# Masked queries and two key copies in place of spread projections, with a new work order, in a two-layer attention and expert kernel

## The chip, the cores and the metric

The kernel runs on one Trainium2 chip, the same program on 8 cores, each with 2 of the 16 batch entries. A time is that of the slowest core, in device microseconds, the median of several runs. Stages are read from one profiled execution of the slowest core.

## The reference

Two layers, each with a cross-attention block and a mixture of 8 experts of which each token uses 2, both added to a stream x of 16 x 128 tokens of width 128.

```python
x = x + _L0_xcond_ref(_layernorm(x), ctx, ctx, tau, delta, ...)   # 16 heads of 8 numbers
x = x + _L0_ffn_ref(_layernorm(x), ...)                           # 8 experts, width 512, relu, 2 of 8
x = x + _L1_xcond_ref(_layernorm(x), ctx, ctx, tau, delta, ...)
x = x + _L1_ffn_ref(_layernorm(x), ...)                           # gelu, softmax gate, 2 of 8
# attention
scores = einsum(q, k) * tau + delta;  a = softmax(scores / sqrt(8));  out = einsum(a, v) @ Wo.T + bo
```

The keys and values of both layers come from ctx, which no layer changes.

## The kernel before, in words

All matmuls are fp32 and stand in the profile as two instructions each. Every engine has its order written out by hand. TensorE's is the string ORDER, in pieces named kind:layer,batch,...: key0 and key1 (key projections of the layers), value, q (query projection, in two halves), A (scores, tokens by keys, for the maxima), mT (turning the maxima), B (scores again, transposed, with each token's maximum taken off), PV (probabilities by values), pT and oT (turning results), wo (output projection), xT1 and xT2 (turning the normalised stream), lg, gT, gb (router, gates, expert bias), H and Y (first and second product of expert e; a H piece is half an expert's, two fp32 matmuls), and fill:n,bank,id, which runs n matmuls of 128x256 bf16 zeros that nobody reads. An engine waits at a piece until what it needs is there; pieces behind it wait too.

A quadrant of 32 partitions holds one group of a head's 8 rows, one row for the shift (delta) and one for the maximum, so 4 heads are multiplied at a time in the four row quadrants. To get there, ScalarE copies each query and key weight into a spread form with zeros between (`spread`, L449 to L459), and TensorE projects it unit by unit (L327, L334, L354), 4 units of 128 rows for the 16 heads. A matmul places the shift over all units (L317), and VectorE adds it and the key bias to each unit of keys (`keys` L566, `late_keys` L578). Queries are scaled by tau and given their bias by ScalarE (L477, units 0 and 1) and VectorE (L622, units 2 and 3).

VectorE takes the maxima of A (L634, four per batch and layer), adds them to the queries (L641), copies PV results (L647), runs the layer norm statistics (L593 to L605), the router (L676 to L733), the second halves of layer 0's hidden units (L747) and adds each expert's result to the stream (`weigh`, L762). ScalarE takes the exponentials (L491), the other hidden units (L515) and copies. GpSimd sets constants and takes the powers for the layer norm (L283) and for layer 1's router (L287). Batch 0 uses PSUM banks 4 to 7, batch 1 banks 0 to 3. SP's queue loads early, ident_q (unit matrix and the query weight of layer 0), attn_w, late and 16 experts; ScalarE's queue loads ctx_w, shifts and b2. Layer 1's keys and values are projected during layer 0's experts.

## Time and profile before

| | us |
|---|---|
| median of 3 runs (118.49 to 119.08) | 118.5 |
| span of the profiled execution, slowest core | 116.4 |
| spans of the 8 cores | 113.3 to 116.4 |
| TensorE busy | 111.6 |
| VectorE busy | 68.2 |
| ScalarE busy | 51.8 |
| GpSimd busy | 10.7 |

PE stands for TensorE's matmuls, PEld for its weight loads, DVE for VectorE, ACT for ScalarE, POOL for GpSimd, SP for the DMA-issuing engine. L426 is line 426. In a row of a timeline or a group, out<-in are tile names and xN is a count; brackets or the last column hold the idle time ahead and what ended it. A busy TensorE may be running fillers.

### The profile page before, as it was taken

Reading aid. Unit: us, or ns where it says so; the run is one execution under the profiler, and the core shown is the slowest. Engines: PE = TensorE matmul, PEld = TensorE weight load, DVE = VectorE, ACT = ScalarE, POOL = GpSimd, SP = SyncE. Lnnn points to the kernel's source line nnn. Section 1 sums busy time; section 2 is a strip of 40 time slices with the busy share of each in tenths; the row PEclk is TensorE's granted clock in tenths of the full one; section 3 lists DMA queues with packets and bytes.
Section 4 is the critical chain, followed back from the end, with each engine's and each line's share of the span. In section 5 each row is a group of like instructions: output and inputs, shape, how many; then the busy total and the mean of one; then the engine's idle time right before and its main releaser. Section 6 shows DMA issues by size and latency. Waiting matters only on the chain.

```text
span 116.4 us, 2968 instructions; the slowest of 8 cores (113.3 to 116.4 us)
## 1 busy us (share of the span) xinstructions
PE 111.6 (96%) x1123; PEld 96.8 (83%) x1123; DVE 68.2 (59%) x245; ACT 51.8 (44%) x148; POOL 10.7 (9%) x19
## 2 busy tenths in 40 slices
PE   6999999999999999999999999899999999999991
PEld 4498888575889999899886899799867989899991
DVE  6575596736787856857926677855712648322231
ACT  2305233443342422180339322684576652766650
POOL 8320000001010000100000011600000015000000
PEclk9999999999999999999999999999999999999999
DMA  2999999999930000000000000000000000000000
GB/s 47 179 293 307 331 345 307 317 338 348 293 127 0 0 3 6 0 0 0 0 6 0 3 0 6 0 0 0 6 0 0 6 0 0 23 0 6 3 0 23
DMA packets 3345, 9.66 MB, mean 83 GB/s; under 512 B 378, under 2 KB 1154, under 8 KB 3332
## 3 DMA queue, kind: packets, MB, share of 16 engines
q1 hardware_dynamic: 3168, 9.27, 25.4%
q10 hardware_dynamic: 164, 0.21, 0.7%
q8 instruction: 9, 0.15, 0.6%
q14 instruction: 4, 0.03, 0.1%
HBM read 9.34 MB, written 0.13 MB: 81 GB/s over the span
## 4 chain that ended last, share of the span: by engine, by line
PE 85%; DVE 7%; DMA 3%; POOL 1%; issue 1%; ACT 1%; ACTq 0%; DVEq 0%
PE bank L433 24%; PE bank L426 22%; PE bank L313 7%; PE bank L389 5%; PE bank L365 4%; PE bank L380 4%; PE bank L354 4%; PE bank L327 3%; DMA shifts_sb<-shifts 3%; PE bank L395 3%; PE bank L373 2%; POOL expd L287 1%; PE bank L418 1%; PE bank L348 1%; DVE k_tile L583 1%
## 5 line engine op out<-in xcount | busy, mean ns | idle before, releaser
L515 ACT ACTIVATE hidden<-bank,late_sb 128x128 f32<-128x128 f32 x96 | 29.6, 365 | 30.5 <-PE bank L426 30.4
L426 PE MATMUL bank<-xt,w_sb 128*128 128x128 f32 x256 | 38.3, 280 | 0.7 <-ACT hidden L515 0.5
L433 PE MATMUL bank<-w_sb,hidden 128*128 128x128 f32 x256 | 36.2, 278 | 0.0
L426 PEld LDWEIGHTS bank<-xt,w_sb 128*128 128x128 f32 x256 | 32.9, 192 | 2.1 <-ACT hidden L515 0.9
L433 PEld LDWEIGHTS bank<-w_sb,hidden 128*128 128x128 f32 x256 | 32.0, 192 | 0.9 <-issue 0.4
L762 DVE SCALAR_TENSOR_TENSOR early_sb<-bank,gates,early_sb 128x128 f32<-128x128 f32 x32 | 11.2, 351 | 13.1 <-PE bank L433 12.5
L313 PE MATMUL bank<-warm 128*128 128x256 bf16 x87 | 14.1, 300 | 1.1 <-DVE warm L773 1.1
L491 ACT ACTIVATE probs<-bank 128x512 f32<-128x512 f32 x16 | 8.3, 602 | 10.0 <-PE bank L380 10.0
L747 DVE TENSOR_SCALAR hidden<-bank,late_sb 128x128 f32<-128x128 f32 x32 | 9.7, 346 | 4.8 <-PE bank L426 4.5
L634 DVE TENSOR_REDUCE max_cols<-bank 128x4 f32<-128x512 f32 x16 | 9.9, 685 | 4.3 <-PE bank L365 4.3
L313 PEld LDWEIGHTS bank<-warm 128*128 128x128 bf16 x87 | 8.9, 109 | 3.8 <-DVE warm L773 1.1
L283 POOL TENSOR_TENSOR rstd<-var_eps,minus_half 128x1 f32<-128x1 f32 x8 | 4.4, 549 | 81.1 <-DVE var_eps L601 81.1
L389 PE MATMUL bank<-probs,v_sb 128*32 128x128 f32 x128 | 6.6, 284 | 0.0
L647 DVE COPY heads_t<-bank 128x128 f32<-128x128 f32 x12 | 3.5, 288 | 4.3 <-PE bank L389 4.1
L477 ACT ACTIVATE q_tile<-bank,q_bias,tau_sc 128x128 f32<-128x128 f32 x8 | 3.2, 454 | 3.4 <-PE bank L354 3.4
L354 PE MATMUL bank<-xt,spread_sb 128*128 128x128 f32 x32 | 4.7, 294 | 0.0
L380 PE MATMUL bank<-q_max,k_tile 32*128 32x128 f32 x128 | 4.6, 279 | 0.1
L365 PE MATMUL bank<-k_tile,q_tile 32*128 32x128 f32 x128 | 4.7, 283 | 0.0
L395 PE MATMUL bank<-ident_sb,heads_t 128*128 128x128 f32 x16 | 4.6, 306 | 0.0
L354 PEld LDWEIGHTS bank<-xt,spread_sb 128*128 128x128 f32 x32 | 4.3, 209 | 0.3
L365 PEld LDWEIGHTS bank<-k_tile,q_tile 32*128 32x128 f32 x128 | 3.9, 186 | 0.7 <-issue 0.4
L389 PEld LDWEIGHTS bank<-probs,v_sb 128*32 128x32 f32 x128 | 2.6, 108 | 2.3 <-issue 0.8
(86 smaller groups left out, 100.6 us busy)
## 6 DMA issues: line engine op xcount, KB each, us to landing
w_sb<-experts SPq DMA_DIRECT2D x16, 512.0 KB, 14.6
attn_w_sb<-attn_w SPq DMA_DIRECT2D x1, 384.0 KB, 6.2
ctx_sb<-ctx_w ACTq DMA_DIRECT2D x1, 192.0 KB, 4.0
...
shifts_sb<-shifts ACTq DMA_DIRECT2D x1, 5.1 KB
```

The lines of the kernel that those rows point to most:

```text
L313: pe.matmul(bank[piece[2]][:, 0:T], warm[:, 0:P], warm[:, :], start=True, stop=True)
L354: last = pe.matmul(bank_of(piece)[:, columns(n)], spread_unit(layer, "q", 2 * half + n), xt[:, b, :], start=True, stop=True)
L365: last = pe.matmul(bank[first_bank(b) + u][:, columns(j)], q_tile[quadrant(u), b, j, :], k_tile[quadrant(u), layer, b, j, :], start=True, ...
L380: last = pe.matmul(bank[first_bank(b) + u][:, columns(j)], k_tile[quadrant(u), layer, b, j, :], q_max[quadrant(u), b, j, :], start=True, s ...
L389: last = pe.matmul(bank_of(piece)[quadrant(j), 0:P], v_sb[:, layer, b, HG * j + u, :], probs[:, b, u, columns(j)], start=True, stop=True)
L426: last = pe.matmul(bank_of(piece)[:, columns(n)], w_sb[:, layer, e, columns(2 * half + n)], xt2[:, b, :], start=True, stop=True)
L433: last = pe.matmul(y_of(layer, b, e), hidden_of(layer, b, e)[:, c, :], w_sb[:, layer, e, FF + c * P:FF + (c + 1) * P], start=c == 0, stop= ...
L491: act.activation(probs[:, b, u, :], bank[n][:, :], ACT.Exp).then_inc(reading(("B", layer, b, 0), n), 1)
L515: ins = act.activation(hidden_of(layer, b, e)[:, c, :], bank_of(piece)[:, columns(n)], (ACT.Relu, ACT.Gelu)[layer], bias=late_sb[:, C_B1 + ...
L634: dve.tensor_reduce(max_cols[:, b, :, at], bank[n][:, :].rearrange("p (j s) -> p j s", s=P), AX.X, ALU.max, negate=True)\
L747: ins = dve.tensor_scalar(hidden_of(layer, b, e)[:, c, :], bank_of(piece)[:, columns(n)], late_sb[:, C_B1 + m:C_B1 + m + 1], 0.0, ALU.add, ...
L762: dve.scalar_tensor_tensor(out=X[:, b, :], in0=y_of(layer, b, e), scalar=gates[:, b, e:e + 1], in1=X[:, b, :], op0=ALU.mult, op1=ALU.add). ...
```

## The change

- Queries are projected once per half piece, without spreading: all 16 heads in their own rows, head 4u+j in quadrant u, slot j. ScalarE and VectorE make four masked copies of them, each keeping one slot j (`q_scale` is tau times a mask, `q_bias` puts the constant of the shift row in a slot that the mask left empty).
- Keys are projected twice, not four times: copy 0 gives up two rows of slot 3 for the shift and maximum rows (used with slots 0 to 2), copy 1 two rows of slot 0 (used with slot 3). Shift, bias and ones come by a first matmul into the same PSUM bank (`placed`), 128 rows deep, of which two are not zero; so the rest of `shifts_sb` is set to zero by VectorE and GpSimd, and ScalarE issues the DMA of the shift rows after waiting for both. ScalarE copies the keys out of PSUM. The spread tiles, their copies and VectorE's key additions go.
- GpSimd makes the unit matrix (memset and affine_select); the second DMA of SP's queue is now batch 1's part of x and the query weight of layer 0. ctx_w grows by 128 columns, attn_w too, early shrinks by 135.
- All orders are new: batch 0 goes first; layer 1's keys and values are projected between the scores of layer 0's batches; pieces of layer 0's batch 1 attention go between expert pieces of batch 0; 37 fillers stand in ORDER, 87 before. ScalarE's hand-set load of the Gelu table behind batch 1's exponentials of layer 1 moves to the end of its order.

```diff
-ROW_SHIFT, ROW_MAX = HD, HD + 1
+HEAD_OF = tuple(0 if j < HG - 1 else 1 for j in range(HG))
+SHIFT_ROWS = (HROWS - HD, 0)
+MAX_ROWS = (HROWS - HD + 1, 1)
+MAX_W = (HG - 1) * P + MAX_ROWS[0] - MAX_ROWS[1] + P
...
-ATTN_W = ((0, "v"), (1, "k"), (1, "v"), (0, "o"), (1, "q"), (1, "o"))
+ATTN_W = ((0, "v"), (1, "k0"), (1, "k1"), (1, "v"), (0, "o"), (1, "q"), (1, "o"))
...
-fill:15,7,0 shift:0 key0:0,0 key0:0,1 key0:1,0 xT1:0,0 key0:1,1 fill:1,1,1 q:0,0,0 q:0,0,1 xT1:0,1 rows:0 fill:5,3,2 A:0,0
-q:0,1,0 q:0,1,1 value:0 fill:12,3,3 mT:0,0,0 mT:0,0,1 fill:3,7,4 A:0,1 B:0,0,0 B:0,0,1 fill:8,0,5 PV:0,0,0 fill:2,2,6 PV:0,0,1
-mT:0,1,0 pT:0,0,0 PV:0,0,2 mT:0,1,1 PV:0,0,3 pT:0,0,1 pT:0,0,2 fill:3,6,7 pT:0,0,3 B:0,1,0 B:0,1,1 oT:0,0 fill:6,4,8 wo:0,0
-PV:0,1,0 PV:0,1,1 fill:2,5,9 pT:0,1,0 PV:0,1,2 pT:0,1,1 PV:0,1,3 fill:1,5,10 pT:0,1,2 fill:2,5,11 pT:0,1,3 fill:2,3,12 xT2:0,0
-fill:4,3,13 oT:0,1 lg:0,0 H:0,0,0,0 wo:0,1 H:0,0,0,1 key1:0 H:0,0,1,0 Y:0,0,0,0 H:0,0,1,1 Y:0,0,0,1 H:0,0,2,0 xT2:0,1 Y:0,0,1,0
...
+fill:13,7,0 rows:0 fill:1,7,1 key0:0,0 fill:1,7,2 xT1:0,0 key0:1,0 fill:1,7,3 q:0,0,0 xT1:0,1 q:0,0,1 key0:0,1 key0:1,1 value:0
+A:0,0 q:0,1,0 value:1 q:0,1,1 key1:0 key1:1 mT:0,0,0 mT:0,0,1 A:0,1 B:0,0,0 fill:1,0,4 B:0,0,1 fill:6,0,5 PV:0,0,0 PV:0,0,1
+mT:0,1,0 pT:0,0,0 PV:0,0,2 PV:0,0,3 mT:0,1,1 pT:0,0,1 pT:0,0,2 pT:0,0,3 B:0,1,0 oT:0,0 B:0,1,1 wo:0,0 fill:2,7,6 PV:0,1,0 PV:0,1,1
+PV:0,1,2 pT:0,1,0 PV:0,1,3 pT:0,1,1 xT2:0,0 pT:0,1,2 pT:0,1,3 H:0,0,0,0 lg:0,0 H:0,0,0,1 oT:0,1 H:0,0,1,0 Y:0,0,0,0 H:0,0,1,1
+Y:0,0,0,1 H:0,0,2,0 Y:0,0,1,0 H:0,0,2,1 wo:0,1 H:0,0,3,0 Y:0,0,1,1 H:0,0,3,1 Y:0,0,2,0 gT:0,0 H:0,0,4,0 H:0,0,4,1 Y:0,0,2,1
+Y:0,0,3,0 H:0,0,5,0 Y:0,0,3,1 xT2:0,1 H:0,0,5,1 Y:0,0,4,0 H:0,0,6,0 Y:0,0,4,1 Y:0,0,5,0 H:0,0,6,1 lg:0,1 Y:0,0,5,1 gb:0,0
+H:0,0,7,0 H:0,0,7,1 Y:0,0,6,0 H:0,1,0,0 Y:0,0,6,1 Y:0,0,7,0 H:0,1,0,1 Y:0,0,7,1 H:0,1,1,0 Y:0,1,0,0 H:0,1,1,1 H:0,1,2,0 Y:0,1,0,1
...
+            if (layer, name) in ((0, "k0"), (0, "k1")):
+                return ctx_sb[:, T:][:, columns(int(name[1]))]
             if (layer, name) == (0, "q"):
-                return ident_sb[:, I_Q0:I_Q0 + P]
+                return second_sb[:, W_Q0:W_Q0 + P]
             return attn_w_sb[:, columns(ATTN_W.index((layer, name)))]
 
-        def spread_unit(layer, name, j):
-
-            return spread_sb[:, layer, "qk".index(name), HG * j:HG * (j + 1), :].rearrange("p u r -> p (u r)")
+        def placed(layer, place):
+
+            return shifts_sb[:, S_PLACE:][:, columns(2 * layer + place)]
+
+        def max_slice(b, j):
+
+            at = j * P + MAX_ROWS[0] - MAX_ROWS[HEAD_OF[j]]
+            return max_cols[:, b, at:at + P]
...
-            sp.dma_start(ident_sb[:, :], ident_q).then_inc(in_ident, 16)
+            sp.dma_start(second_sb[:, :], second).then_inc(in_second, 16)
...
+            pool.memset(shifts_sb[:, S_ROWS:S_ROWS + N_ROWS], 0.0).then_inc(shifts_zeros, 1)
+            pool.memset(ones_sb[:, :], 1.0).then_inc(pool_step, 1)
             pool.memset(minus_half[:, :], -0.5)
+            pool.wait_ge(pool_step, 1)
+            pool.affine_select(out=ident_sb[:, :], in_=ones_sb[:, :], pattern=[[-1, P]], base=0, channel_multiplier=1,
+                               compare_op=ALU.is_equal, fill=0.0).then_inc(ident_ready, 1)
             pool.memset(euler[:, :], float(np.e)).then_inc(pool_step, 1)
             pool.memset(v_sb[:, :, :, :, :], 0.0).then_inc(pool_step, 1)
-            pool.memset(spread_sb[:, 1, :, :, :], 0.0).then_inc(spread_zeros_late, 1)
-            pool.wait_ge(pool_step, 2)
+            pool.wait_ge(pool_step, 3)
             pool.memset(v_sb[:, :, :, :, ONE_COL:ONE_COL + 1], 1.0).then_inc(v_const_ready, 1)
...
                 elif kind == "key0":
-                    b, half = piece[1:]
-                    pe.wait_ge(spread_ready[0][1], 1)
-                    for n in range(2):
-                        last = pe.matmul(bank_of(piece)[:, columns(n)], spread_unit(0, "k", 2 * half + n), ctx_t[:, tokens(b)],
-                                         start=True, stop=True)
-                    last.then_inc(attn_full, 1)
+                    b, place = piece[1:]
+                    pe.wait_ge(in_shifts, 16)
+                    pe.matmul(bank_of(piece)[:, 0:P], placed(0, place), shifts_sb[:, tokens(b)], start=True, stop=False)
+                    pe.wait_ge(in_ctx, 16)
+                    pe.matmul(bank_of(piece)[:, 0:P], attn_weight(0, f"k{place}"), ctx_t[:, tokens(b)], start=False, stop=True)\
+                      .then_inc(attn_full, 1)
                 elif kind == "key1":
-                    j = piece[1]
-                    if j == 0:
-                        pe.wait_ge(spread_ready[1][1], 1)
-                    pe.matmul(bank[j // 2][:, (j % 2) * T:(j % 2 + 1) * T], spread_unit(1, "k", j), ctx_t, start=True, stop=True)\
+                    place = piece[1]
+                    pe.wait_ge(in_attn_w, 16)
+                    pe.matmul(bank_of(piece)[:, 0:T], placed(1, place), shifts_sb[:, 0:T], start=True, stop=False)
+                    pe.matmul(bank_of(piece)[:, 0:T], attn_weight(1, f"k{place}"), ctx_t, start=False, stop=True)\
                       .then_inc(attn_full, 1)
...
                     layer, b, half = piece[1:]
                     pe.wait_ge(*read_out(("xT1", layer, b)))
-                    pe.wait_ge(spread_ready[layer][0], 1)
-                    for n in range(2):
-                        last = pe.matmul(bank_of(piece)[:, columns(n)], spread_unit(layer, "q", 2 * half + n), xt[:, b, :],
-                                         start=True, stop=True)
-                    last.then_inc(attn_full, 1)
+                    if layer == 0:
+                        pe.wait_ge(in_second, 16)
+                    pe.matmul(bank_of(piece)[:, 0:P], attn_weight(layer, "q"), xt[:, b, :], start=True, stop=True).then_inc(attn_full, 1)
...
-                                             k_tile[quadrant(u), layer, b, j, :], start=True, stop=True)
+                                             k_tile[quadrant(u), layer, HEAD_OF[j], tokens(b)], start=True, stop=True)
...
             act.dma_start(ctx_sb[:, :], ctx_w).then_inc(in_ctx, 16)
-            act.dma_start(shifts_sb[:, :], shifts).then_inc(in_shifts, 16)
+            act.wait_ge(shifts_zeros, 2)
+            act.dma_start(shifts_sb[0:2, :], shifts).then_inc(in_shifts, 16)
             act.dma_start(b2_sb[:, :, :], b2.rearrange("e (a d) -> e a d", a=LAYERS)).then_inc(in_b2, 16)
 
-            def spread(layer, name):
...
-                act.activation(spread_sb[:, layer, "qk".index(name), :, 0:HD],
-                               attn_weight(layer, name).rearrange("p (h e) -> p h e", e=HD), ACT.Copy)\
...
+            def keys(b, place):
+                piece = ("key0", b, place)
+                act.wait_ge(*full(piece))
+                act.activation(k_tile[:, 0, place, tokens(b)], bank_of(piece)[:, 0:P], ACT.Copy).then_inc(reading(piece), 1)
+
+            def late_keys(place):
+                piece = ("key1", place)
+                act.wait_ge(*full(piece))
+                act.activation(k_tile[:, 1, place, :], bank_of(piece)[:, 0:T], ACT.Copy).then_inc(reading(piece), 1)
...
                 for j in range(2):
-                    ins = act.activation(q_tile[:, b, j, :], bank_of(piece)[:, columns(j)], ACT.Identity,
-                                         scale=tau_sc[:, b:b + 1], bias=q_bias[:, b, layer, j:j + 1])
+                    ins = act.activation(q_tile[:, b, j, :], bank_of(piece)[:, 0:P], ACT.Identity,
+                                         scale=q_scale[:, b, j:j + 1], bias=q_bias[:, b, layer, j:j + 1])
...
+            rows_everywhere(); keys(0, 0); turned(0, 0); turned(0, 1); queries(0, 0); keys(0, 1); keys(1, 0); keys(1, 1); values(0)
+            queries(0, 1); late_keys(0); values(1); late_keys(1); exponential(0, 0, 0); exponential(0, 0, 1); exponential(0, 0, 2)
+            exponential(0, 0, 3); heads(0, 0, 3); exponential(0, 1, 0); exponential(0, 1, 1); exponential(0, 1, 2); exponential(0, 1, 3)
...
+            exponential(1, 1, 1); exponential(1, 1, 2); exponential(1, 1, 3); heads(1, 1, 3); hidden_units(1, 0, 5, 0)
...
+            hidden_units(1, 1, 7, 1); load_table(ACT.Gelu, 2)
...
-            def shift_rows():
-                dve.wait_ge(*full(("shift", 0)))
-                dve.tensor_copy(shift_tile[:, :], bank_of(("shift", 0))[:, 0:T]).then_inc(reading(("shift", 0)), 1)
-
-            def keys(b, j):
-                piece = ("key0", b, j // 2)
-                if j % 2 == 0:
-                    dve.wait_ge(*full(piece))
-                if (b, j) == (0, 0):
-                    dve.wait_ge(*read_out(("shift", 0)))
-                ins = dve.scalar_tensor_tensor(out=k_tile[:, 0, b, j, :], in0=bank_of(piece)[:, columns(j % 2)],
-                                               scalar=early_sb[:, E_BK + j:E_BK + j + 1], in1=shift_tile[:, tokens(b)],
-                                               op0=ALU.add, op1=ALU.add)
-                if j % 2:
-                    ins.then_inc(reading(piece), 1)
-
...
             def statistics(layer, k, b):
                 if b in x_last:
                     dve.wait_ge(*x_last[b])
-                stepped["statistics", b] = mark(dve.bn_stats(stats[:, b, :], X[:, b, :]))
+                elif b:
+                    dve.wait_ge(in_second, 16)
...
+            def query_scales(b):
+                stepped["scales", b] = mark(dve.tensor_scalar(q_scale[:, b, :], q_mask, early_sb[:, E_TAU + b:E_TAU + b + 1], SCALE,
+                                                              ALU.mult, ALU.mult))
+
+            def query_biases(b):
+                dve.wait_ge(dve_step, stepped["scales", b])
+                for layer in range(LAYERS):
+                    dve.scalar_tensor_tensor(out=q_bias[:, b, layer, :], in0=q_scale[:, b, :],
+                                             scalar=early_sb[:, E_BQ + layer:E_BQ + layer + 1], in1=q_one,
                                              op0=ALU.mult, op1=ALU.add).then_inc(q_bias_ready, 1)
...
+            dve.memset(shifts_sb[:, 0:S_ROWS], 0.0).then_inc(shifts_zeros, 1)
+            stepped["max_cols"] = mark(dve.memset(max_cols[:, :, :], 0.0))
             dve.wait_ge(in_early, 16)
-            statistics(0, 0, 0); statistics(0, 0, 1); aggregate(0, 0, 0); aggregate(0, 0, 1); guard_variance(0, 0, 0)
-            guard_variance(0, 0, 1); query_biases(); shift_rows(); keys(0, 0); normalise(0, 0, 0); keys(0, 1); keys(0, 2)
-            normalise(0, 0, 1); keys(0, 3); keys(1, 0); keys(1, 2); keys(1, 1); keys(1, 3); queries(0, 0); add_attention_bias(0, 0)
-            add_attention_bias(0, 1); maximum(0, 0, 0); maximum(0, 0, 1); maximum(0, 0, 2); maximum(0, 0, 3); queries(0, 1)
+            query_scales(1); statistics(0, 0, 0); aggregate(0, 0, 0); guard_variance(0, 0, 0); query_biases(1); statistics(0, 0, 1)
+            aggregate(0, 0, 1); normalise(0, 0, 0); guard_variance(0, 0, 1); query_scales(0); query_biases(0); add_attention_bias(0, 0)
+            normalise(0, 0, 1); queries(0, 0); maximum(0, 0, 0); maximum(0, 0, 1); maximum(0, 0, 2); maximum(0, 0, 3); queries(0, 1)
             queries_with_maxima(0, 0, 0); queries_with_maxima(0, 0, 1); maximum(0, 1, 0); maximum(0, 1, 1); maximum(0, 1, 2)
...
+            maximum(0, 1, 3); heads(0, 0, 0); heads(0, 0, 1); heads(0, 0, 2); queries_with_maxima(0, 1, 0); queries_with_maxima(0, 1, 1)
+            denominators(0, 0); softmax_end(0, 0); turned_heads(0, 0); add_to_stream("wo", 0, 0); statistics(0, 1, 0)
...
+def kept(place, along):
+
+    out = np.array(along, np.float32)
+    r = np.arange(P) % HROWS
+    out[..., (r == SHIFT_ROWS[place]) | (r == MAX_ROWS[place])] = 0.0
+    return out
+
+
+def places(bias):
+
+    r = np.arange(P) % HROWS
+    rows = []
+    for place in range(2):
+        ones = kept(place, bias)
+        ones[r == MAX_ROWS[place]] = 1.0
+        rows.append(np.stack([(r == SHIFT_ROWS[place]).astype(np.float32), ones]))
+    return np.concatenate(rows, 1)
```

## Rows read from the trace of the kernel before

**Rows 1.** The head of the page and its busy time of TensorE.

```profile
span 116.4 us, 2968 instructions; the slowest of 8 cores (113.3 to 116.4 us)
...
PE 111.6 (96%) x1123; PEld 96.8 (83%) x1123; DVE 68.2 (59%) x245; ACT 51.8 (44%) x148; POOL 10.7 (9%) x19
```

**Rows 2.** Timeline (start us, us, engine line), TensorE, core 5 (the slowest), prologue.

```profile
1.06 3.38 PE L313 MATMUL bank<-warm 128*128 128x256 bf16 x15 [1.06 <-DVE warm L773]
4.64 1.21 PE L317 MATMUL bank<-shifts_sb 2*128 2x256 f32 x2 [0.20 <-DMA shifts_sb<-shifts]
5.78 2.93 PE L327 MATMUL bank<-ctx_sb,spread_sb 128*128 128x128 f32 x12
...
9.78 1.37 PE L354 MATMUL bank<-xt,spread_sb 128*128 128x128 f32 x8
...
12.48 1.17 PE L365 MATMUL bank<-k_tile,q_tile 32*128 32x128 f32 x32
```

**Rows 3.** The same timeline, TensorE, core 3 (the shortest).

```profile
4.11 0.69 PE L317 MATMUL bank<-shifts_sb 2*128 2x256 f32 x2
...
9.33 1.17 PE L365 MATMUL bank<-k_tile,q_tile 32*128 32x128 f32 x32
```

**Rows 4.** Chain of waits in order of time (start, us, what), stage 2.

```profile
15.19 1.31 PE bank L313 x12
...
19.32 0.98 PE bank L313 x8
...
23.70 1.10 PE bank L380 x32
...
27.83 0.36 PE bank L389 x8
```

**Rows 5.** Timeline, stage 2: maxima, two sets of exponentials, first expert matmul.

```profile
13.72 2.49 DVE L634 TENSOR_REDUCE max_cols<-bank 128x4 f32<-128x512 f32 x4 [0.87 <-PE bank L365]
...
19.39 2.07 ACT L491 ACTIVATE probs<-bank 128x512 f32<-128x512 f32 x4 [3.78 <-PE bank L380]
...
24.87 2.07 ACT L491 ACTIVATE probs<-bank 128x512 f32<-128x512 f32 x4 [1.63 <-PE bank L380]
...
30.02 0.69 PE L426 MATMUL bank<-xt,w_sb 128*128 128x128 f32 x4
```

**Rows 6.** Windows: length, PE, PEld, DVE, ACT, POOL busy, granted clock, DMA.

```profile
12.47:30.01 17.54, 17.54 (x273) 13.03 (x273) 11.64 (x32) 6.16 (x14) 0.55 (x1) 1.00 1.00 330
30.01:114.20 84.19, 82.86 (x802) 75.31 (x801) 48.79 (x188) 41.69 (x124) 6.00 (x7) 1.00 0.04 13
```

**Rows 7.** Timeline, TensorE: two real gaps in stage 3.

```profile
73.92 0.71 PE L426 MATMUL bank<-xt,w_sb 128*128 128x128 f32 x4 [0.27 <-ACT hidden L515]
...
75.25 0.30 PE L348 MATMUL bank<-ident_sb,xn 128*128 128x128 f32 x1 [0.17 <-DVE xn L605]
```

**Rows 8.** Groups by line and form: queries, layer 1's keys, table loads.

```profile
L354 PE MATMUL bank<-xt,spread_sb 128*128 128x128 f32 x32 | 4.7, 294 | 0.0
...
L524 ACT ACT_TABLE_LOAD x3 | 3.8, 1283 | 0.1
...
L334 PE MATMUL bank<-ctx_sb,spread_sb 128*128 128x256 f32 x8 | 2.1, 380 | 0.0
```

**Rows 9.** Groups by line and form: powers and memsets.

```profile
L287 POOL TENSOR_TENSOR expd<-euler,shifted 128x8 f32<-128x8 f32 x2 | 3.3, 1647 | 5.8 <-DVE shifted L700 5.8
...
L291 POOL MEMSET v_sb<- 128x2048 f32 x1 | 1.8, 1804 | 0.0
...
L774 DVE MEMSET spread_sb<- 128x1024 f32 x1 | 0.9, 912 | 0.2 <-issue 0.2
```

**Rows 10.** DMA issues by line: KB each, us to landing.

```profile
attn_w_sb<-attn_w SPq DMA_DIRECT2D x1, 384.0 KB, 6.2
ctx_sb<-ctx_w ACTq DMA_DIRECT2D x1, 192.0 KB, 4.0
```

**Rows 11.** Timeline, GpSimd: the first two powers.

```profile
5.41 1.07 POOL L283 TENSOR_TENSOR rstd<-var_eps,minus_half 128x1 f32<-128x1 f32 x2 [1.75 <-DVE var_eps L601]
```

279 lines of the change are left out of this document (118 added, 161 removed).

## The prediction

> **What bounds the kernel now.** I read the busy table first, then the spans of the cores, the timelines by engine, and the chain of waits. The profiled execution has a span of 116.4 us, and TensorE is busy for 111.6 us of it [rows 1]; the timed median is 118.5 us, so 2.1 us lie outside the span. That 96% is not all useful: TensorE runs 87 filler matmuls (`warm` by `warm`) that nobody reads.
>
> The cores tell where the slowest one loses. Core 3 is the shortest, 113.3 us, core 5 the longest, 116.4 us [rows 1]. On core 5 the first score matmuls (piece A:0,0) start at 12.48 us [rows 2], on core 3 at 9.33 us [rows 3]: 3.15 us apart, and the spans are 3.1 us apart. So everything behind A:0,0 takes the same time on all cores, and the spread is made ahead of it. There the difference is TensorE's clock: the 15 opening fillers take 3.38 us on core 5, 0.225 us each [rows 2], and 12 later ones take 1.31 us, 0.109 us each [rows 4]; these are the 1.2 and the 2.4 GHz level. On core 3 the pair of matmuls behind the fillers takes 0.69 us [rows 3], on core 5 1.21 us [rows 2]: core 3 was already up, core 5 stays down through the key projections (12 in 2.93 us, ahead of which TensorE sat idle) and is up during the query projections.
>
> I cut the span in three. Prologue: 0 to 12.48. Stage 2, attention of layer 0: 12.48 to 30.02, the first expert matmul [rows 5]. Stage 3, all else. In stage 2 the granted clock is 1.00 and TensorE is called busy for 17.54 of 17.54 us [rows 6], but the chain of waits goes through fillers: 45 of them, about 4.9 us by 0.109 each; the two largest stand in [rows 4]. This stage is bound by what the fillers cover: VectorE's maxima (four in 2.49 us), ScalarE's exponentials (four in 2.07 us, twice) [rows 5]. In stage 3 TensorE itself is the bound: 82.86 of 84.19 us [rows 6], with real gaps only here and there, of 0.2 to 0.3 us [rows 7], and 21 fillers (2.3 us).
>
> **Stage 3, the safest term.** Only work taken off TensorE counts here. (a) Queries: four pieces lie in this stage, of 4 instructions each before, of 2 after. Their 16 instructions are half of the query group's 32 [rows 8]; in the steady stretch an instruction of 128 fp32 columns takes what a filler takes, 0.11 us (4 key or query instructions 0.45), so 8 fewer are 0.9 us. (b) Layer 1's keys: 8 instructions of 256 columns [rows 8], twice the columns of a query's, so 0.22 each, 1.75 us, and its values, 4 of 0.112, 0.45 us, move to stage 2: 2.2 us off. The new key pieces are four fp32 matmuls as before (two placements, two projections), so nothing is saved there, only moved. (c) Fillers 21 to 12: 1.0 us. (d) One transpose and the first router product come in from stage 2: +0.25 us. Sum 3.9 us off. The four key additions that leave VectorE here hold TensorE up once, by a gap like those of [rows 7]; I set that against new ones. The remaining gaps I leave as they are, since I followed the new order through experts 0 to 7 of batch 0: VectorE's router and its hidden halves stay within 0.3 us of TensorE at three places (first Y:0,0,2,0, which waits for weigh(0,0,0); H:0,1,2,1; A:1,0), about what the old order has. On ScalarE the Gelu table, loaded by hand right behind batch 1's exponentials, is now loaded behind the heads copy, ahead of hidden_units(1,0,5,0): 1.28 us [rows 8], while TensorE has Y, H, transposes and the output projection to do, some 3 us, before it needs that piece; without them it would cost the 1.3. Bounds: 2 us less (no gaps), 2 us more.
>
> **Stage 2.** Counted from A:0,0 (+0). A ends at +1.1, the four maxima at +3.7 in both kernels [rows 5], then the maxima are turned. The old order puts 12 fillers there; the new one has a query piece, layer 1's values, a query piece and two key pieces: 0.22+0.45+0.22+0.89+0.89 = 2.7 us, ending at +3.8. So (b) above is hidden altogether; were the maxima not there, it would cost its 2.2 us again. ScalarE's added copies (keys, 0.28 to 0.39 each by its like) end at about +4.4, just ahead of A:0,1. A:0,1 and both halves of B end at +6.7 in place of +6.8, as VectorE's second query scaling and maxima additions pace them as before, and the four exponentials run from +6.9 in both. Behind them the new order takes PV pieces without fillers between, turns batch 1's maxima when they end (+8.3), and has B:0,1 over at +11.8, not +12.3 [rows 4]. Then four exponentials (2.07), the last PV piece done at +14.5 (old: +15.7 [rows 4]), a heads copy, a transpose and the copy of the turned stream, each about 0.3: first expert matmul at +15.4, where the old order has +17.54 [rows 5]. The old one waits behind oT:0,1 and lg; the new one does these later. Gain 2.1 us. Bounds: 0.5 (the exponentials pace it anyway and only B's part is won) and 2.6.
>
> **Prologue.** Removed: the spread copies, shift matmul and shift copy, VectorE's eight key additions (each ahead of a wait). Kept in number: TensorE's key matmuls. Queries halved. Added: the shift rows come by a DMA that ScalarE issues only after two memsets. The DVE one is 768 columns where the first of before has 1024 in 0.91 us [rows 9], so it ends at about 1.85; issue is thus 0.8 us later than before. Behind that wait on ScalarE lie b2's DMA, the table load and the copies, the first of which is due at 6 us, so only the shift rows themselves are late. They landed at 4.6 [rows 2], behind ctx's packets on the same queue, which grow from 192 to 256 KB [rows 10]; I take 4.9, bounds 4.6 and 5.5. TensorE's fillers (13) end at 3.95, so it idles up to there for about 1 us. From 4.9 the pieces to A:0,0 are: rows, 3 fillers, 4 key pieces, 2 transposes, 2 query pieces, values; at 1.2 GHz 1.25+0.65+3.8+0.4+0.95+0.95 = 8.0 us, at 2.4 GHz 4.2 us. On core 5 the clock came up some 4 us after its last idle stretch (5.8 to about 10) [rows 2]; the same here puts 4.3 us at the low level, then 1.9 to 2.4 us: A:0,0 at 11.6. Query scaling and the key copy on ScalarE allow 11.2. On SP's queue the attention weights grow from 384 to 448 KB; they took 6.2 us [rows 10], land at about 8, and are wanted at 10.5 (values); late and the experts behind them come 0.2 us later, the first expert wanted at 27 us. Bounds: 9.4 (up at once, as on core 3) and 13.3 (never up). Gain 0.9 us.
>
> GpSimd now makes the unit matrix with affine_select, which no row shows. It must be through with that, 264+128 memset columns, two small ones and v_sb (1.80 us [rows 9]) when the first deviation is wanted at 5.41 us [rows 11]: 3.4 us without it, so 2.0 us are free, and 0.8 more because batch 0's transpose comes only at 7.5. Lower bound: a memset's rate (1.80 us for 2048 columns), 0.1 us. Upper: the rate of the power, (1.65-0.54)/7 = 0.16 us an element [rows 9, 11], 20 us for 128. It compares and fills, so it is nearer to the memset; I take under 1 us, hidden.
>
> **Sum.** 116.4 - 3.9 - 2.1 - 0.9 = 109.5 us of span; with 2.1 outside, 111.6 us. Cross-check: 50 fillers fewer, 48 of them at 0.109, are 5.2 us, and eight query matmul pairs 0.9 to 1.8 us.
>
> **The rivals.**
> (1) Less comes over: stage 2 gives 0.5 only, and stage 3 keeps new waits of about 1.5 us in place of the fillers that were dropped. For it: the exponentials and maxima are untouched, and fillers do not cost where the wait is real. 111.6+1.6+1.5 = 114.7.
> (2) More: all cores' clocks up early (A:0,0 at 9.4) or no gaps in stage 3: 109.4.
> (3) The fillers were holding the clock up. Stage 2 has 9 instead of 45, and its waits of 0.2 to 0.5 us are now empty. If TensorE ran stage 2 at 1.2 GHz, some 8 of its 15.4 us, which are TensorE's own on the path, double, and the prologue stays low to 13.3: 111.6+8+1.7 = 121.3. It decides from 7 us of full-rate work done at half rate. Against it: no idle gap of mine is longer than the one at the foot of the prologue, and the rows show a fall or a late rise only around that one.
> The Trainium skill, page "TensorE: Matmul & The Clock Gate", Part 1, says that the throttled state is the default, which activity releases; by that, a stage stripped of 36 of its 45 fillers speaks for (3), 121.3 against 111.6. The prologue on core 5 agrees with it, and no row of before shows a stretch as thin as the new stage 2.
> (4) affine_select is slow. Each us beyond 2.8 comes on top: slower than before from 9.7 us, 128.8 us by the power's rate.
> The Trainium skill, page "GPSIMD Engine Reference", 2.1, puts about 6 us on the first call of freshly loaded code; by that alone (4) would give 114.8. The first two powers here take 1.07 us together [rows 11], with no such charge.
>
> **How the numbers follow.** Forecast (110 to 113.5) 0.55; (1) 0.22; (2) 0.10; (3) 0.05; (4) 0.05, of which 0.02 slower than before; 0.03 for waits that eat all of it (same). Measurement can tell about 0.5%, 0.6 us, from no change. Faster 0.90, same 0.03, slower 0.07. The range leaves out (3), the slow half of (4) and the tails: 109.0 to 115.0.
>
> **What would show it.** Right: A:0,0 at 11 to 12 us on the slowest core, first expert matmul 15 to 16 us later, and some 80 us from there to the last Y matmul; layer 1's key pieces under the first maxima. Wrong: filler-like spacing of 0.2 us behind A:0,0 (3), TensorE waiting for ident or xn near 7 us (4), H pieces that wait for ScalarE or VectorE more than in [rows 7] (1).

## The result, and the profile after

The changed kernel takes 111.35 us (median of 4 runs, 111.13 to 111.86) against 118.5 us: a ratio of 0.938, 95% interval 0.933 to 0.943. The forecast was 111.6. The total agrees; its three terms do not, and none of the three times named ahead as signs of being right came out: the first scores start at 13.14 us (11 to 12 was named), the first expert matmul 16.4 us later (15 to 16), and the rest takes 77.25 us (some 80). (Here and in the experiments the ratios leave out executions more than 1.5% above the kernel's fastest or with a whole die at a lower clock, seven of e1's nine and four of e10's six among them, so a median can lie above its ratio, and e1 has none.)

The page of the profiled execution (111.13 us), to be held against [rows 1]:

```profile
span 109.4 us, 2822 instructions; the slowest of 8 cores (105.9 to 109.4 us)
...
PE 101.5 (93%) x1055; PEld 90.2 (82%) x1055; DVE 64.9 (59%) x235; ACT 51.8 (47%) x150; POOL 10.7 (10%) x21
```

TensorE does 10 us less, and its idle time has grown. Where, the windows of the slowest core (core 0) tell, cut at A:0,0 and at the first expert matmul as in [rows 6] (columns as there):

```profile
0.00:13.14 13.14, 9.38 (x45) 7.59 (x45) 5.38 (x20) 3.93 (x10) 4.14 (x13) 1.00 0.79 223
13.14:29.53 16.39, 15.32 (x238) 10.77 (x238) 10.70 (x29) 7.21 (x17) 0.55 (x1) 1.00 1.00 336
29.53:109.40 79.87, 76.79 (x774) 71.86 (x774) 48.84 (x187) 40.67 (x123) 6.05 (x7) 1.00 0.05 16
```

To compare kernels I take three lengths from the starts of TensorE's matmuls: prologue (0 to A:0,0, the slowest core's), stage 2 (A:0,0 to the first expert matmul), stage 3 (from there to the start of the last matmul). In these two kernels the last two hardly differ between the cores of a run, so they tell 0.1 us.

| us | rows land, all cores | prologue | stage 2 | stage 3 |
|---|---|---|---|---|
| before | 4.1 to 4.6 | 12.48 | 17.53 to 17.61 | 83.78 to 83.86 |
| after | 5.4 to 7.7 | 13.14 | 16.31 to 16.40 | 77.23 to 77.29 |
| change | | +0.66 | -1.15 | -6.53 |
| forecast | 4.9 | -0.9 | -2.1 | -3.9 |

"Rows land" is the first matmul that uses the shift rows; where TensorE is not idle ahead of it, as on most cores before, the rows may have been there earlier. The three changes add up to the 7.0 us of span (116.4 to 109.4).

The prologue in TensorE's timeline, core 0; it answers to [rows 2]:

```profile
1.11 2.96 PE L322 MATMUL bank<-warm 128*128 128x256 bf16 x13 [1.11 <-DVE warm L753]
6.71 1.25 PE L326 MATMUL bank<-shifts_sb 128*128 128x264 f32 x2 [2.65 <-DMA shifts_sb<-shifts]
...
7.97 0.63 PE L331 MATMUL bank<-shifts_sb 128*128 128x128 f32 x2
...
13.14 1.17 PE L368 MATMUL bank<-k_tile,q_tile 32*128 32x128 f32 x32
```

And core 7, the shortest, which answers to [rows 3]:

```profile
5.74 0.71 PE L326 MATMUL bank<-shifts_sb 128*128 128x264 f32 x2 [1.72 <-DMA shifts_sb<-shifts]
...
9.68 1.17 PE L368 MATMUL bank<-k_tile,q_tile 32*128 32x128 f32 x32
```

On both TensorE waits for the shift rows (2.65 and 1.72 us); on core 7 it is then at the 2.4 GHz level at once, on core 0 it stays at 1.2 GHz (0.21 us for an instruction of 128 columns) almost to A:0,0. (The level is read from the instructions' times: the granted clock of 1.00 in the first of the windows above says nothing of it, as core 0's first clock record starts only at 12.05 us.) What is issued when, timeline of core 0:

```profile
0.78 0.40 ACTq L448 DMA_DIRECT2D ctx_sb<-ctx_w  x1
...
1.16 0.70 DVE L754 MEMSET shifts_sb<- 128x768 f32 x1
...
1.32 0.29 POOL L298 TENSOR_SCALAR_AFFINE_SELECT ident_sb<-ones_sb 128x128 f32<-128x128 f32 x1
...
1.70 0.42 SPq L271 DMA_DIRECT2D attn_w_sb<-attn_w  x1
1.89 0.50 ACTq L450 DMA_DIRECT2D shifts_sb<-shifts  x1
```

In the kernel before (timeline of core 5) the rows went ahead of the attention weights:

```profile
1.17 0.59 ACTq L446 DMA_DIRECT2D shifts_sb<-shifts  x1
...
1.65 0.42 SPq L266 DMA_DIRECT2D attn_w_sb<-attn_w  x1
```

Stage 2, timeline of core 0 (TensorE, and ScalarE's exponentials of batch 0), which answers to [rows 4] and [rows 5]:

```profile
15.23 0.60 PE L338 MATMUL bank<-shifts_sb 128*128 128x256 f32 x2
...
18.80 0.65 PE L383 MATMUL bank<-q_max,k_tile 32*128 32x128 f32 x16
19.82 0.28 PE L322 MATMUL bank<-warm 128*128 128x256 bf16 x1 [0.36 <-DVE max_cols L609]
20.03 0.73 PE L383 MATMUL bank<-q_max,k_tile 32*128 32x128 f32 x16
...
20.82 2.07 ACT L493 ACTIVATE probs<-bank 128x512 f32<-128x512 f32 x4 [3.27 <-PE bank L383]
...
29.53 0.68 PE L429 MATMUL bank<-xt,w_sb 128*128 128x128 f32 x4
```

Layer 1's key pieces (15.23) lie under the first maxima, as forecast. But between the halves of batch 0's B (18.80 and 20.03) one filler waits for a maximum.

In stage 3 the wait of TensorE for ScalarE's hidden units, 0.5 us in all before (one of its two is in [rows 7]), is gone; what is left in the whole span for VectorE and the rows (view of waits, TensorE, core 0: us in total, times, longest):

```profile
PE bank L326 <- DMA shifts_sb<-shifts: 2.6, 1, 2.6
...
PE bank L322 <- DVE max_cols L609: 0.4, 1, 0.4
PE bank L353 <- DVE xn L581: 0.3, 1, 0.3
PE bank L383 <- DVE q_max L617: 0.2, 1, 0.2
```

### The profile page after: what moved, and what is told of

It is laid out like the page before. It is cut to its first block, busy times and chain, and to the rows that moved or that the text cites. A ratio compares the mean times of both kernels' runs of the same rounds, so it can differ in the third digit from the quotient of the medians.

```text
span 109.4 us, 2822 instructions; the slowest of 8 cores (105.9 to 109.4 us)
## 1 busy us (share of the span) xinstructions
PE 101.5 (93%) x1055; PEld 90.2 (82%) x1055; DVE 64.9 (59%) x235; ACT 51.8 (47%) x150; POOL 10.7 (10%) x21
## 4 chain that ended last, share of the span: by engine, by line
PE 85%; DMA 4%; DVE 4%; ACT 2%; issue 1%; POOL 1%
PE bank L429 28%; PE bank L436 26%; DMA shifts_sb<-shifts 4%; PE bank L383 4%; PE bank L368 4%; PE bank L392 3%; PE bank L359 2%; ACT probs L493 2%; PE bank L398 2%; PE bank L322 2%; PE bank L376 2%; PE bank L421 2%; PE bank L331 1%; PE bank L353 1%; PE bank L333 1%
## 5 line engine op out<-in xcount | busy, mean ns | idle before, releaser
L436 PE MATMUL bank<-w_sb,hidden 128*128 128x128 f32 x256 | 37.6, 277 | 0.0
L738 DVE SCALAR_TENSOR_TENSOR second_sb<-bank,gates,second_sb 128x128 f32<-128x128 f32 x16 | 5.6, 347 | 10.6 <-PE bank L436 10.6
L322 PE MATMUL bank<-warm 128*128 128x256 bf16 x37 | 8.0, 337 | 1.5 <-DVE warm L753 1.1
L322 PEld LDWEIGHTS bank<-warm 128*128 128x128 bf16 x37 | 4.2, 119 | 2.9 <-DVE warm L753 1.1
L738 DVE SCALAR_TENSOR_TENSOR early_sb<-bank,gates,early_sb 128x128 f32<-128x128 f32 x16 | 5.5, 346 | 1.7 <-PE bank L436 1.4
L383 PE MATMUL bank<-q_max,k_tile 32*128 32x128 f32 x128 | 5.7, 292 | 0.2 <-DVE q_max L617 0.2
L392 PE MATMUL bank<-probs,v_sb 128*32 128x128 f32 x128 | 5.6, 280 | 0.3
L383 PEld LDWEIGHTS bank<-q_max,k_tile 32*128 32x128 f32 x128 | 4.4, 185 | 1.1 <-DVE q_max L617 0.4
L597 DVE TENSOR_SCALAR q_tile<-bank,q_scale,q_bias 128x128 f32<-128x128 f32 x8 | 2.9, 406 | 3.8 <-PE bank L359 3.8
L479 ACT ACTIVATE q_tile<-bank,q_bias,q_scale 128x128 f32<-128x128 f32 x8 | 3.3, 466 | 1.1 <-PE bank L359 1.1
```

What stands on the lines that cost most here:

```text
L322: pe.matmul(bank[piece[2]][:, 0:T], warm[:, 0:P], warm[:, :], start=True, stop=True)
L383: last = pe.matmul(bank[first_bank(b) + u][:, columns(j)], k_tile[quadrant(u), layer, HEAD_OF[j], tokens(b)], q_max[quadrant(u), b, j, :], ...
L392: last = pe.matmul(bank_of(piece)[quadrant(j), 0:P], v_sb[:, layer, b, HG * u + j, :], probs[:, b, u, columns(j)], start=True, stop=True)
L436: last = pe.matmul(y_of(layer, b, e), hidden_of(layer, b, e)[:, c, :], w_sb[:, layer, e, FF + c * P:FF + (c + 1) * P], start=c == 0, stop= ...
L738: dve.scalar_tensor_tensor(out=X[b], in0=y_of(layer, b, e), scalar=gates[:, b, e:e + 1], in1=X[b], op0=ALU.mult, op1=ALU.add).then_inc(rea ...
```

## The experiments

All edits are to the changed kernel. Ratios are to the kernel before, with 95% intervals; the changed kernel has 0.938.

| kernel | rows land | prologue | stage 2 | stage 3 | median us | ratio |
|---|---|---|---|---|---|---|
| e1 | 4.0 to 4.5 | 14.30 | 16.99 to 20.42 | 77.2 to 77.3 | 117.59 | none |
| e2 | 5.3 to 7.0 | 10.89 | 16.56 to 17.11 | 77.2 | 111.24 | 0.917 to 0.936 |
| e3 | 5.3 to 7.1 | 12.60 | 16.63 to 17.48 | 79.3 to 79.5 | 113.85 | 0.953 to 0.966 |
| e4 | 4.8 to 7.4 | 13.30 | 17.35 to 17.67 | 82.4 to 82.5 | 117.83 | 0.990 to 0.998 |
| e5 | 5.4 to 7.2 | 13.51 | 15.66 to 16.90 | 76.4 to 76.6 | 111.68 | 0.933 to 0.950 |
| e6 | 4.9 to 6.9 | 13.39 | 16.31 to 16.32 | 79.3 to 79.4 | 113.60 | 0.954 to 0.966 |
| e7 | 4.2 to 5.8 | 11.65 | 16.31 to 17.15 | 77.2 to 77.3 | 110.24 | 0.921 to 0.942 |
| e8 | 4.5 to 5.8 | 11.55 | 15.65 to 16.95 | 76.4 to 76.6 | 108.27 | 0.909 to 0.923 |
| e9 | 4.5 to 5.9 | 10.07 | 15.65 to 17.22 | 76.4 to 76.5 | 108.65 | 0.908 to 0.925 |
| e10 | 4.8 to 6.3 | 10.39 | 15.65 to 17.47 | 76.4 to 76.5 | 110.48 | 0.903 to 0.919 |
| e11 | 5.0 to 6.0 | 10.53 | 15.65 to 15.78 | 76.5 to 76.6 | 107.77 | 0.903 to 0.913 |

**e1: the rows without the wait.**

```diff
-        shifts_sb = sb("shifts_sb", [P, N_SHIFTS])
+        shifts_sb = sb("shifts_sb", [2, N_SHIFTS])
...
-            act.wait_ge(shifts_zeros, 2)
-            act.dma_start(shifts_sb[0:2, :], shifts).then_inc(in_shifts, 16)
+            act.dma_start(shifts_sb[:, :], shifts).then_inc(in_shifts, 16)
...
-            pool.memset(shifts_sb[:, S_ROWS:S_ROWS + N_ROWS], 0.0).then_inc(shifts_zeros, 1)
...
-            dve.memset(shifts_sb[:, 0:S_ROWS], 0.0).then_inc(shifts_zeros, 1)
```

> The shift tile has only its two real rows, as before the change: no zeroed rows, so no memsets of it on VectorE and GpSimd and no wait of ScalarE ahead of the transfer. The placements and the rows multiply 2 rows instead of 128. Theory (the transfer is late because ScalarE issues it only after the memsets): the first matmul behind the opening fillers starts at 4.4 to 4.8 us on every core instead of 5.4 to 7.7, A:0,0 on the slowest core at about 11.1 instead of 13.1, stages 2 and 3 stay at 16.4 and 77.25 us, total about 109.3. Rival (the traffic of the larger context and attention transfers makes it late, whenever it is issued): first matmul at 5.5 or later, A:0,0 at 12.5 or later, total above 110.8. Second rival (2-row matmuls between 128-row ones cost TensorE about 0.1 us at each change): stage 2 is longer by some 0.4 us and the gain is cut to match.

TensorE's timeline of the slowest core (core 6):

```profile
4.46 1.24 PE L325 MATMUL bank<-shifts_sb 2*128 2x264 f32 x2 [0.39 <-DMA shifts_sb<-shifts]
...
5.95 0.79 PE L330 MATMUL bank<-shifts_sb 2*128 2x128 f32 x2
6.67 0.80 PE L332 MATMUL bank<-ctx_sb 128*128 128x128 f32 x2
...
14.30 2.09 PE L367 MATMUL bank<-k_tile,q_tile 32*128 32x128 f32 x32
```

The rows land at 4.0 to 4.5, so the lateness comes with the wait; the theory's times do not follow. Six of eight cores run A:0,0 at the lower level (up to 2.09 us; 1.17 at the upper), and the median is 117.59 us (113.85 to 129.5). TensorE is idle for no more than 0.39 us ahead of the rows on any core, so the lower level does not need a long idle stretch; what keeps it here is not shown. Each change between 2-row and 128-row matmuls also costs time: 0.72 us from the placement to the projection here, where two instructions at the lower level take 0.42 in the changed kernel. The Trainium skill, page "TensorEngine Tiling (Array Packing)", Key Properties, says that a change of tiling mode drains TensorE; these rows agree, if a 2-row matmul counts as another mode. The zeroed 128-row tile earns its memsets.

**e2: a bridge of fillers.** `fill:13,7,0` becomes `fill:25,7,0`.

> Only the opening fillers: 25 instead of 13, so that TensorE is busy until about 6.7 us, where the shift rows land on the slowest core. Theory (the prologue is slow because TensorE idles for 2.65 us and then runs at the low level, 0.21 us for an instruction of 128 columns): the matmuls behind the shift rows run at 0.11 us each from the start on most cores, A:0,0 at about 10.5 to 11 on the slowest, total about 109. Rival (the level does not depend on that idle stretch, only the rows' landing counts): A:0,0 as before at 12 to 13.1, total 111.0 to 111.6, and on cores where the rows land at 5.4 us the fillers cost up to 1.3 us.

TensorE's timeline of the core with the latest A:0,0 (core 5):

```profile
1.11 5.42 PE L322 MATMUL bank<-warm 128*128 128x256 bf16 x25 [1.11 <-DVE warm L753]
6.95 0.71 PE L326 MATMUL bank<-shifts_sb 128*128 128x264 f32 x2 [0.42 <-DMA shifts_sb<-shifts]
...
10.89 1.17 PE L368 MATMUL bank<-k_tile,q_tile 32*128 32x128 f32 x32
```

The rows are as late as in the changed kernel, yet all eight cores run the prologue behind them at the upper level: 3.9 us from the rows to A:0,0 instead of the 6.4 of core 0 there. So the late rows cost their lateness and, on core 0, 2.5 us for the level behind them. The fillers both shorten the idle stretch and keep TensorE busy for longer; which of the two raises the level is not told apart. The length of the idle stretch alone does not decide it: in e7 core 7 idles for 1.71 us ahead of the rows and is at the upper level (0.11 us an instruction), while cores 3 to 5 idle for 0.49 to 0.69 us and are at the lower (0.21); in the kernel before, cores 4 and 7 do not idle there and are at the lower. The total is not told apart from the changed kernel's: the intervals overlap, and stage 2 has become longer by 0.2 to 0.7 us, in part by the stall told of from e5 on (0.22 us on three cores, 0.49 on core 7).

**e3: layer 1's keys and values late again.** In TensorE's order `value:1 key1:0 key1:1` go from stage 2 to behind `gb:0,0`; ScalarE's copies likewise.

> Undoes one part: layer 1's key pieces and values go back between the experts of batch 0 and those of batch 1, with ScalarE's copies of them; nothing takes their place under the first maxima. Theory (they are hidden there and cost TensorE 2.2 us in stage 3): stage 2 stays 16.4 us, stage 3 grows from 77.25 to 79.5, total about 113.5. Rival (moved work pushes other work, so the move is worth less): stage 2 gets shorter by 0.5 us or more, or stage 3 grows by 1 us or less; total 112 to 112.7. If the thinner stage 2 also lowers TensorE's clock, stage 2 grows by several us.

```profile
15.95 0.64 PE L376 MATMUL bank<-ident_sb,max_cols 128*128 128x128 f32 x4 [2.06 <-DVE max_cols L609]
16.69 2.05 PE L368 MATMUL bank<-k_tile,q_tile 32*128 32x128 f32 x32
```

Stage 3 grows by 2.2 us, exactly the term. Stage 2 grows too, by 1.1 us on most cores: in the timeline of core 0 TensorE idles for 2.06 us under the maxima, and A:0,1 behind it takes 2.05 us instead of 1.17, at a granted clock of 0.53 (16.69 to 18.74 us).

**e4: the old order behind stage 2.** TensorE, ScalarE, VectorE and GpSimd follow the old lists, without the key and value pieces, from `oT:0,1` and `lg:0,0` on; these two stand just ahead of `H:0,0,0,0`, so stage 2 is 1.0 us longer too.

> The new kernel's arithmetic and its order up to the first expert matmul; from there the old order on TensorE, ScalarE, VectorE and GpSimd, with layer 1's keys and values left out of it (they are done in stage 2) and the 21 old fillers. It shows what the order alone is worth in stage 3. My prediction counted 1.0 us for fillers and 0.25 the other way there, and no change in the waits. Theory (the part of stage 3's 6.5 us that the prediction lacks, 2.6 us, is waits that only the new order avoids): stage 3 about 80.6 to 81.2 us instead of 77.25, total 114.5 to 115. Rival (those waits went because VectorE and ScalarE have less to do, whatever the order): stage 3 about 78 us, total 112.

```profile
49.03 0.30 PE L353 MATMUL bank<-ident_sb,xn 128*128 128x128 f32 x1 [1.39 <-DVE xn L582]
```

Stage 3 is 82.45 us, 5.2 more than in the new order and more than the theory's 81.2. The largest single piece is the one shown, TensorE's wait for layer 1's first `xn` (timeline, core 0): 1.66 us from the last expert matmul's start to this one. In the old kernel three of four key pieces and the values stood just there and covered that wait. So the old order would have kept only 1.3 of the 3.0 us of work taken off stage 3. The rest of the 5.2 us is spread: by the starts of the matmuls PV and pT take as long as in the kernel before (2.85 and 1.49 us, against 2.16 and 1.05 in the new order), and the H pieces, without that wait, 32.1 us (30.4).

**e5: no filler between the halves of B.** `fill:1,0,4`, `fill:1,2,7` and `fill:1,4,11` are taken out.

> Takes out the three single fillers that stand between the two halves of a B piece (fill:1,0,4, fill:1,2,7, fill:1,4,11). The first of them writes bank 0 and so waits until a maximum of batch 1 has read that bank: 0.36 us of idle TensorE behind VectorE's max_cols, with B:0,0,1 queued behind it. Theory (this wait is one reason why stage 2 gave 1.2 us and not 2.1): B:0,0,1 starts 0.8 us earlier against A:0,0, the exponentials too, stage 2 is 15.6 to 16.0 us instead of 16.40, stage 3 0.2 to 0.4 shorter, total 110.2 to 110.7. Rival (the next wait, the heads copies that VectorE does only behind batch 1's maxima, takes all of it): stage 2 stays within 0.15 us of 16.40, total 111 to 111.4.

Timeline of TensorE, core 3:

```profile
18.79 1.10 PE L383 MATMUL bank<-q_max,k_tile 32*128 32x128 f32 x32
...
24.50 0.27 PE L398 MATMUL bank<-ident_sb,heads_t 128*128 128x128 f32 x1 [1.13 <-issue]
```

B runs through; on four cores stage 2 is 15.66 to 15.80 us, on all stage 3 is 0.7 shorter. But on the other four a new stall of up to 1.13 us stands in stage 2, for which the profile names no releaser ("issue"), and the total stays.

**e6: e3 with fillers in the empty place.** `fill:16,3,13` ahead of `mT:0,0,0`.

> The kernel with layer 1's keys and values late, with 16 fillers in the place under the first maxima that they left. With that place empty TensorE idled for 2.06 us, A:0,1 behind it took 2.05 us instead of 1.17, and stage 2 was 17.4 instead of 16.4. Theory (the idle time lowered TensorE's clock, and that is all of the 1.0 us): A:0,1 takes 1.17 again, stage 2 is 16.4, stage 3 stays 79.5, total 113.3. Rival (the key pieces' place mattered for another reason, such as the copies on ScalarE): stage 2 stays at 17 or more.

```profile
15.29 0.64 PE L376 MATMUL bank<-ident_sb,max_cols 128*128 128x128 f32 x4 [0.31 <-DVE max_cols L609]
16.03 1.17 PE L368 MATMUL bank<-k_tile,q_tile 32*128 32x128 f32 x32
```

Core 0 again: A:0,1 is back at 1.17 us at a granted clock of 1.00, stage 2 at 16.31 us on all cores. The 1.1 us of e3 was the clock.

**e7: the rows ahead of the attention weights.**

```diff
-            act.wait_ge(shifts_zeros, 2)
-            act.dma_start(shifts_sb[0:2, :], shifts).then_inc(in_shifts, 16)
...
+            sp.wait_ge(shifts_zeros, 2)
+            sp.dma_start(shifts_sb[0:2, :], shifts).then_inc(in_shifts, 16)
             sp.dma_start(attn_w_sb[:, :], attn_w).then_inc(in_attn_w, 16)
```

> The shift rows' transfer goes on SyncE's queue, ahead of that of the attention weights, in place of ScalarE's; it still waits for both memsets and is issued at about 1.9 to 2.3 us as before. 128-row zeroed tile and all else as in the changed kernel. Theory (of the lateness, only some 0.7 us is the wait, the rest is the 448 KB of attention weights, issued at 1.70 us, ahead of the rows): the rows land at 4.5 to 5.1 us on all cores instead of 5.4 to 7.7, A:0,0 on the slowest core at 11 to 12, total 109.5 to 110.5. Rival (the wait makes all of it): rows at 5.4 to 7.7 as before, total 111.3.

```profile
1.88 0.31 SPq L272 DMA_DIRECT2D shifts_sb<-shifts  x1
2.24 0.35 SPq L273 DMA_DIRECT2D attn_w_sb<-attn_w  x1
```

Issued no earlier (1.88 against 1.89, issues of core 0), the rows land at 4.2 to 5.8 us (six cores by 4.8) instead of 5.4 to 7.7. So about 0.7 us of the lateness is the wait itself (the issue moved from 1.17 to 1.89), and 1 to 2 us is what the wait put ahead of the rows: the 448 KB of attention weights. The rows are also off ScalarE's queue here, where they stood behind ctx. But ctx lands at 3.7 to 4.3 us in the changed kernel, and the rows' two packets of 4 KB start only at 4.26 and 5.78 us on its core 0, so ctx is not what they waited for; whether the other queue helps by itself is not shown. (Core 0's stage 2 of 17.15 us has 0.73 us of e5's stall.)

**e8: both, and no split fillers.** e7, `fill:17,7,0`, and e5's removals.

> The rows ahead of the attention weights on SyncE's queue, 17 opening fillers instead of 13 (to about 4.8 us), and the three fillers between B halves taken out. Theory (rows early, TensorE never idle ahead of them, so its clock comes up at about 5 us and stays): A:0,0 at 9 to 10 us on the slowest core, stage 2 15.7 to 16.1, stage 3 77, total 106.5 to 108. Rival 1 (values of layer 0, ahead of A:0,0, wait for the attention weights, which are issued 0.6 us later): A:0,0 at 10 to 10.5, total 108 to 109. Rival 2 (the clock stays low on some cores although TensorE is never idle): A:0,0 at 11.5 on these, total 109.5 or more.

```profile
20.72 0.38 PE L378 MATMUL bank<-ident_sb,max_cols 128*128 128x128 f32 x2 [1.17 <-issue]
```

Faster than the changed kernel: 108.27 us. Two cores whose rows land at 5.7 and 5.8 still idle, 0.9 us on core 0, and run low (A:0,0 at 11.5). And three cores have the stall "issue", 1.17 us on core 1 (timeline of TensorE).

**e9: layer 1's expert weights held.** As e8, and SyncE waits for the first expert matmul (`sp.wait_ge(h_full, 1)`) ahead of them.

> The kernel with the rows ahead of the attention weights and 17 opening fillers, and SyncE waits for the first expert matmul before it issues the transfers of layer 1's expert weights. With those running, on three of eight cores TensorE stood still in the middle of stage 2 for 0.9 to 1.2 us with no releaser in the profile, 1.4 us after a 16 KB packet of the instruction queue, which on the other cores came earlier. Theory (the weights' traffic holds up TensorE's next block of instructions): stage 2 is 15.65 us on all eight cores, no such stall, the 16 KB packet is earlier against A:0,0; stage 3 stays 76.5 us, since layer 1's weights are wanted only 30 us later; total 107 to 108, by the slowest prologue. Rival (the block is asked for late whatever the traffic): three or so cores keep 16.6 to 17 us. Second rival: the held weights arrive too late, stage 3 is longer.

Windows of core 3 (columns as above), and its DMA queues between 17.5 and 18.0 us:

```profile
14.00:15.00 1.00, 0.84 (x28) 0.87 (x32) 0.52 (x2) 0.00 (x0) 0.00 (x0) 1.00 1.00 324
...
17.00:18.00 1.00, 0.78 (x16) 0.26 (x17) 1.00 (x4) 1.00 (x3) 0.00 (x0) 1.00 1.00 336
```

```profile
q8 instruction: 1, 0.02, 11.6%
```

The expectation fell: four cores keep the stall. But layer 0's weights alone hold the DMA engines at about 1.00 up to 18 us (0.95 to 1.09 in each us from 12 on), and the one 16 KB packet of the queue called instruction starts at 17.76, 8.3 us behind A:0,0; on the cores without a stall it starts 5.3 to 5.7 us behind.

**e10: e9 with `fill:22,7,0`.**

> As the run with the layer 1 weights held, with 22 opening fillers instead of 17, so that TensorE is busy to about 5.9 us, past the latest landing of the rows seen on that queue (5.84 us), where two cores fell idle for 0.9 us and then ran their prologue at the low level. Theory (idle TensorE ahead of the rows is what is left of the slow prologue): A:0,0 at 9.7 to 10.2 us on all cores, stage 2 15.65, stage 3 76.5, total 106.2 to 107. Rival (the level does not follow from the idle time): A:0,0 at 11.5 on the slowest core again, total 108.

Prologue 10.39 us at the most, and every core at the upper level, as the theory has it; but core 4 is so with 0.78 us of idle time ahead of the rows, and the fillers have made the busy stretch longer as well, so that the idle time is what decides stays argued, not shown. The stall stays on three cores (stage 2 16.93 to 17.47 us there), and the total gains nothing that the intervals tell; the median is 2 us above e8's, and no trace shows why.

**e11: weights held from layer 0's fifth expert on.**

```diff
                 for e in range(EXPERTS):
+                    if (layer, e) == (0, 4):
+                        sp.wait_ge(*full(("B", 0, 0, 1)))
                     sp.dma_start(w_sb[:, layer, e, :], ...)
```

(e10's wait for the first expert matmul is taken out.)

> 22 opening fillers, the rows ahead of the attention weights on SyncE's queue, no fillers between B halves, as in the run before; but SyncE now holds back the expert weights from layer 0's fifth on (not only layer 1's) until the second half of batch 0's B piece is done, at about 16.5 us. With only layer 1's held, four of eight cores still stood still for 0.8 to 1.8 us in stage 2, but layer 0's 4 MB kept the DMA engines at 0.98 to 1.2 busy up to 19 us, so traffic was not excluded as the cause. Theory (any weights' traffic holds up the 16 KB packet of TensorE's instructions, which started 5.3 to 5.8 us behind A:0,0 on cores without a stall and 8.0 to 8.9 us behind it on those with one): the first four experts are in by about 11 to 12 us, the DMA engines are quiet until 16.5, the packet starts 5.8 us or less behind A:0,0 on all cores, stage 2 is 15.65 us on all, A:0,0 at 9.7 to 10.4, total 106.0 to 107.0. Rival (the block is asked for late on some cores, whatever the traffic): the packet is still 8 us behind A:0,0 on three or four cores, these have 16.4 to 17.5 us of stage 2, total 108 or more. Second rival: the held experts come too late, with TensorE waiting for them in stage 3.

Windows of core 3, and its queues between 14.0 and 14.5 us:

```profile
14.00:15.00 1.00, 1.00 (x37) 1.00 (x41) 0.37 (x2) 0.00 (x0) 0.00 (x0) 1.00 0.13 45
15.00:16.00 1.00, 1.00 (x37) 0.88 (x31) 0.86 (x2) 0.00 (x0) 0.00 (x0) 1.00 0.05 8
```

```profile
q8 instruction: 1, 0.02, 11.9%
```

With the DMA engines nearly idle, the packet starts at 14.07 us, 4.8 us behind A:0,0 (2.7 to 4.9 on all cores); no core has a stall in stage 2, which is 15.65 us on seven cores and 15.78 on the eighth. So the stall needs the weights' traffic. Traffic alone does not make it: in the kernel before and in e6, with the DMA engines as busy, the packet starts 4.4 to 6.0 us behind on all cores. 107.77 us (106.79 to 108.93), ratio 0.908: the best version, 3% below the changed kernel, though its interval overlaps those of e8 to e10.

## Why the prediction was right in its sum and wrong in its terms

**Prologue: wrong, in sign too.** The step that failed is "I take 4.9, bounds 4.6 and 5.5" for the rows' landing; they landed at 5.4 to 7.7. I priced the wait by its length (0.8 us; it was 0.7), but not what it lets pass: the rows' transfer was issued behind that of the attention weights, which had been behind it before (e1, e7). The price of the low level held: 6.4 us from the rows to A:0,0 on core 0, forecast 6.7. Its reason did not: core 5 before had idled for only 0.20 us [rows 2], so no idle stretch of note stands there for its clock to have come up behind, and e1, e2 and e7 show that the idle time alone does not set the level. 0.7 us lost where 0.9 was to be won.

**Stage 2: half of its gain.** "The four exponentials run from +6.9 in both" failed: they run from +7.68. I had read the 9 fillers of this stage as free and not looked at the bank that each claims. `fill:1,0,4` writes bank 0, where a maximum of batch 1 is still reading, and holds up the second half of batch 0's B. Without it the exponentials run from +6.7 to +6.8 and stage 2 is 15.65 us on the cores without a stall (e5, e11), near the forecast's 15.4. The hidden part held: layer 1's keys and values cost stage 2 nothing, and taking them out gave nothing back (e3, e6).

**Stage 3: the counted work right, the waits wrong.** By the starts of the matmuls, line by line (core 5 before, core 0 after): queries 1.86 to 1.04 us (-0.82, forecast -0.9), keys -1.73 and values -0.48 (forecast -1.75 and -0.45). The fillers gave 0.34 of 1.0: behind the last of `fill:4,7,9` the next piece starts only 0.6 us later, since it waits for VectorE's `xn`. What failed is "the remaining gaps I leave as they are": the same number of instructions took 1.92 us less in the H pieces, 0.31 in Y, 1.54 in PV, pT and mT together, and 0.42 more in B, 3.35 us in all. The 0.42 in B are the fillers between its halves (e5, without them, has the old 2.21 us again). The others were waits and changes between 32-row and 128-row shapes; how much of each is not shown. e4 puts nearly all of them down to the order: the new work under the old order has a stage 3 of 82.45 us, with PV, pT and the H pieces as slow as before. My bound of 2 us on the gaps was too narrow: it let this term reach 5.9, and it measured 6.5.

The misses, +1.6, +1.0 and -2.6 us, cancel by luck. The total is no evidence for the steps.

**The rivals.** (1) and (2) did not come about as written, though each had its part: less from stage 2, more from stage 3. (3), the clock, is real but not here: e3 prices a 2.06 us idle stretch in stage 2 at 1.1 us, far from the 8 us of the rival, and in the changed kernel A:0,1 takes 1.17 us. The Trainium skill, page "TensorE: Matmul & The Clock Gate", Part 1, has the throttled state as the default and activity as what releases it; e2, e3 and e6 agree with it, and by it layer 1's keys under the maxima do two jobs, their own and that of the fillers that stood there. (4) fell: affine_select takes 0.29 us. The Trainium skill, page "GPSIMD Engine Reference", 2.1, has about 6 us for the first call of freshly loaded code; no such charge shows ahead of this instruction at 1.32 us.
